# Value matmuls four heads at a time, eight probability buffers, w1 loaded in two stages, zero rows cleared once

## Chip, core and metric

One core of a Trainium2 chip runs the whole program. The metric is the device time of one execution in microseconds (us). TensorE is called PE, its weight loads PEld, VectorE DVE, ScalarE ACT, GpSimd POOL, and SyncE, which here only issues DMAs, SP.

## What is computed

A transformer layer on 1024 tokens of width 256: attention with 16 heads of width 16, then a mixture of 32 experts of which each token takes 4, and a shared expert.

```python
x = x + attn(layernorm(x), w_attn, w_proj)      # causal softmax, 16 heads of 16
h = rmsnorm(layernorm(x)) * norm_w
topk_w, topk_ids = top_k(softmax(h @ router_w.T), 4)
routed = sum_k topk_w[k] * (silu(g_k) * u_k) @ w2[id_k],   g_k, u_k = split(h @ w1[id_k])
out = x + layernorm(x) + routed + (silu(h @ sg) * (h @ su)) @ sd
```

All weights are f32. w1 is 8 MB, w2 4 MB.

## The kernel before

Tokens lie in 8 tiles of 128 (`TILES`). The program has four stretches. First the projections and the transposed stacks of queries and keys are made. Then comes attention. Then a tail in which the last tile is routed, the shared expert is computed and the tables for the experts are made. Last a loop over 63 blocks of 128 rows, one expert each, and the gathering of its results.

**Attention** is a list of steps written out by hand, one step per unit `u`, and the same list runs on every engine in order. There are `NB` = 96 units (`B_UNITS`). In tiles 0 to 3 a unit is two heads of one tile of queries (8 units per tile), in tiles 4 to 7 one head (16 units per tile). `B_FIRST[i]` is the first unit of tile i. In step u PE does, in this order: the key scores of unit u+1 (`score_keys`, L656, into one of two pairs of PSUM banks, after the exponentials of unit u-1 have read it); the scores by rows of some later tile, from which DVE takes the row maxima (`score_rows`, L592 and L595, two banks in turn; DVE L990); the values of unit u-1 (`sum_values`, L680); and small jobs for a finished tile (`pe_at`: transposes, projection, router). ACT takes the exponential of unit u (L888, L892) into one of `P_RING` = 4 buffers `probs`. POOL zeroes the part above the diagonal (`mask`, L514).

**Values.** A value matmul has 17 columns of weights (`v_ext`, 16 values and a one for the denominator) and 128 columns of probabilities. Head h writes PSUM partitions from 32 (h % 4), so four heads of a group of four fill the four strips of bank 6. Before the change two heads are done together: in tiles 0 to 3 those of one unit, in tiles 4 to 7 those of two units, in every second step. For each of the i+1 tiles of keys it issues the one head and then the other. Each f32 matmul stands in the profile as two MATMULs and two LDWEIGHTS.

**Finishing a tile.** When all values of tile i are summed, ACT copies bank 6 out (`o_sb`, L923) one step after `B_FIRST[i+1]`; PE waits for that copy (`o_copied`) before the first values of the next tile. Then PE and DVE and POOL and ACT pass the tile on: `o_turn`, `norm`, `y_turn`, `proj`, `residual`, `rstd`, `h`, `h_turn`, `logits`, `top`, `rank`, `slot`, each some steps after the one before. POOL then scatters the tile's rows to `xs_dram` in four indirect DMAs (L525). `xs_dram` holds for each expert a region of 1152 rows, filled from the front.

**Zero rows.** The last block of an expert is not full. When tile 6 is counted (`PAD_TILE`), DVE writes the row where each expert's rows so far end (`pad_i`, L1103), SP loads these into registers and writes 256 zero rows there for each of 32 experts (L419, 8 MB in all), and the scatters of tile 7 wait for all of it (`padded`). SP's load of the last eighth of w2 (L399) stands behind these writes.

**The tail.** DVE makes the table of the blocks (L1149 to L1163), two tables of positions (`positions`, L1126 to L1128, one half in step NB+2 and one after the shared expert's first results), the offsets (`w_off`, `x_row`, L1177 and L1178), the place of each pair (L1182 to L1189), `block_onehot` (L1195), and between these adds the shared expert's results (`add_shared`, L1170). PE computes the shared expert (`up` L732, `shared_out` L744). `shared_out(t)` waits for `add_shared(t-2)`. Only after `shared_out(7)` does PE turn the first loaded rows (L802). ACT computes one half of `block_row` (L936) before it copies the first turned rows (L947); POOL the other (L541). SP loads rows (L431) when `x_row` is there and all scatters have landed.

## Time and profile before

| what | value |
|---|---|
| median of 3 runs | 429.57 us (429.38 to 429.92) |
| span of the profiled execution | 429.3 us |
| PE busy | 364.9 us, 85% |
| DVE busy | 257.6 us, 60% |
| ACT busy | 174.9 us, 41% |
| POOL busy | 154.4 us, 36% |
| mean granted clock of PE | 0.934 of full speed |
| DMA | 50.66 MB |

The profiled execution is told by its span, from the first to the last instruction; no other time was taken of it. Busy shares are means over stretches with different limits, so they say little by themselves. A group of instructions has the sum of its busy time, the mean time of one, and the idle time before it.

### The profile page before, as it was taken

What the parts mean: (1) busy time and instruction counts of PE and PEld (TensorE: products, weight loads), DVE (VectorE), ACT (ScalarE), POOL (GpSimd) and SP (SyncE); (2) the same over time, 40 slices, a digit from 0 to 9 for tenths busy, and PEclk for the clock granted to TensorE, in tenths of its full rate; (3) what the DMA queues carried; (4) which work ended last, traced back from release to release, by engine and by line L of the source; (5) the groups of instructions that cost most, each with busy time, mean ns of one, the idle gap of its engine ahead of it and who ended that gap; (6) DMA issues with size and microseconds to landing.
All of it is one profiled execution on the core that took longest, in us unless ns stands there. A gap on an engine that the chain in (4) does not pass through costs nothing.

```text
span 429.3 us, 9260 instructions
## 1 busy us (share of the span) xinstructions
PE 364.9 (85%) x3270; PEld 264.9 (62%) x3271; DVE 257.6 (60%) x686; ACT 174.9 (41%) x313; POOL 154.4 (36%) x261
## 2 busy tenths in 40 slices
PE   1889877998999998999999997968999999999500
PEld 1566653344667766767787773547888888888300
DVE  4467666798886776577541315851555555555467
ACT  1456640143355454454466645122334334334100
POOL 4212210122345451522514351070555555555500
PEclk9999985599999999999999999896999999999955
DMA  7994000001020211102103068933355455444295
GB/s 223 361 350 148 0 2 1 0 3 52 26 76 30 84 38 52 50 2 63 38 18 122 14 227 291 313 108 106 123 152 164 149 159 158 147 153 140 88 309 179
DMA packets 43491, 50.66 MB, mean 118 GB/s; under 512 B 4160, under 2 KB 40160, under 8 KB 43456
## 3 DMA queue, kind: packets, MB, share of 16 engines
q1 hardware_dynamic: 38896, 37.73, 28.2%
q0 software_dynamic: 4560, 12.46, 8.6%
q8 instruction: 23, 0.38, 0.4%
q14 instruction: 12, 0.10, 0.1%
HBM read 28.08 MB, written 22.02 MB: 117 GB/s over the span
## 4 chain that ended last, share of the span: by engine, by line
PE 62%; DVE 16%; SPq 6%; DMA 5%; issue 4%; ACT 4%; POOL 2%; POOLq 0%; DVEq 0%; ACTq 0%
PE ps L824 14%; PE ps L680 13%; PE ps L592 7%; PE ps L835 6%; PE ps L656 5%; DVE row_max L990 4%; SPq L419 4%; DVE x_sb L1236 4%; PE ps L802 3%; PE ps L576 3%; ACT qk_tok L869 2%; PE ps L614 2%; PE ps L829 2%; PE ps L699 1%; SPq L416 1%
## 5 line engine op out<-in xcount | busy, mean ns | idle before, releaser
L990 DVE TENSOR_REDUCE row_max<-ps 128x1 f32<-128x512 f32 (+3 forms) x152 | 94.0, 656 | 25.6 <-PE ps L595 17.7
L549 POOL DMA_INDIRECT pair_dram<-ys_sb,row_i x63 | 60.6, 962 | 55.3 <-DVE ys_sb L1221 40.7
L680 PE MATMUL ps<-probs,v_ext 128*17 128x128 f32 x1152 | 74.9, 275 | 0.0
L514 POOL TENSOR_SCALAR_AFFINE_SELECT probs<-probs 128x128 f32<-128x128 f32 (+1 forms) x96 | 31.5, 332 | 105.0 <-ACT probs L892 56.0
L824 PE MATMUL ps<-w_sb,xs_feat 128*128 x252 | 68.2, 394 | 0.7 <-ACT xs_feat L947 0.3
L892 ACT ACTIVATE probs<-ps 128x640 f32<-128x640 f32 (+3 forms) x64 | 53.5, 864 | 36.1 <-PE ps L656 35.9
L592 PE MATMUL ps<-k_stack,q_stack 98*128 98x512 bf16 (+3 forms) x192 | 58.8, 353 | 10.3 <-DVE row_max L990 8.0
L680 PEld LDWEIGHTS ps<-probs,v_ext 128*17 128x17 f32 x1152 | 54.3, 97 | 18.0 <-issue 11.5
L824 PEld LDWEIGHTS ps<-w_sb,xs_feat 128*128 128x128 f32 x252 | 47.8, 195 | 12.2 <-issue 6.3
L656 PE MATMUL ps<-q_stack,k_stack 98*128 98x128 bf16 x576 | 47.6, 221 | 0.4 <-ACT probs L892 0.2
L525 POOL DMA_INDIRECT xs_dram<-h_tok,slot_i x32 | 33.1, 1033 | 30.2 <-DMA xs_dram<-zeros 16.7
L941 ACT ACTIVATE silu_sb<-ps 128x128 f32<-128x128 f32 x63 | 17.5, 278 | 64.8 <-PE ps L824 64.8
L656 PEld LDWEIGHTS ps<-q_stack,k_stack 98*128 98x128 bf16 x576 | 36.5, 99 | 10.5 <-issue 5.8
L1204 DVE COPY act_feat<-ps 128x128 f32<-128x128 f32 x63 | 18.4, 292 | 39.0 <-PE ps L829 38.9
L835 PE MATMUL ps<-w_sb,act_feat 128*128 x126 | 37.7, 382 | 0.0
L888 ACT ACTIVATE probs<-ps 128x256 f32<-128x256 f32 (+3 forms) x32 | 22.0, 703 | 33.2 <-PE ps L656 33.1
L592 PEld LDWEIGHTS ps<-k_stack,q_stack 98*128 98x128 bf16 x192 | 18.6, 100 | 26.4 <-DVE row_max L990 18.6
L1221 DVE COPY ys_sb<-ps 128x256 f32<-128x256 f32 x63 | 26.8, 425 | 12.4 <-PE ps L835 12.4
L802 PE MATMUL ps<-ident,xs_tok 128*128 128x128 f32 x126 | 24.9, 282 | 4.0 <-DMA xs_tok<-xs_dram 4.0
L947 ACT ACTIVATE xs_feat<-ps 128x256 f32<-128x256 f32 x63 | 24.3, 385 | 8.6 <-PE ps L802 5.4
L595 PE MATMUL ps<-future_b,ident_b 128*128 128x128 bf16 x128 | 26.9, 238 | 0.0
L614 PE MATMUL ps<-ident_b,qk_tok 128*98 128x128 bf16 x256 | 20.1, 233 | 6.2 <-ACT q_stack L876 2.9
(157 smaller groups left out, 456.9 us busy)
## 6 DMA issues: line engine op xcount, KB each, us to landing
w_sb<-in_L_ffn_w SPq DMA_DIRECT2D x2, 4096.0 KB, 25.0
xs_dram<-zeros SPq DMA_DIRECT2D x32, 256.0 KB
xs_tok<-xs_dram SPq DMA_DIRECT2D x63, 128.0 KB, 2.2
w_sb<-in_L_ffn_w SPq DMA_DIRECT2D x8, 512.0 KB
gathered<-pair_dram SPq DMA_DIRECT2D x8, 512.0 KB, 7.4
x_sb<-in_L_attn_x SPq DMA_DIRECT2D x4, 256.0 KB, 3.7
out_x<-x_sb SPq DMA_DIRECT2D x8, 128.0 KB, 2.9
pair_dram<-ys_sb,row_i POOLq DMA_INDIRECT x63, 2.7
```

Of the source, the lines that this page charges most:

```text
L514: pool.affine_select(out=v, in_=v, compare_op=ALU.is_ge, fill=0.0, base=0, pattern=[[0, len(heads)], [1, P]], channel_multiplier=-1).then_ ...
L525: pool.indirect_dma_start(xs_dram, bass.IndirectOffsetOnAxis(slot_i[:, i:i + 1], 0), h_tok[:, i // TOPK, :], None).then_inc(scattered, 16)
L549: pool.indirect_dma_start(pair_dram, bass.IndirectOffsetOnAxis(row_i[:, b:b + 1], 0), ys_sb[:, b % RING, :], None).then_inc(ys_stored[b % ...
L592: last = pe.matmul(ps[:, bank, n * kw:(n + 1) * kw], q_stack[0:ROWS, i, h, :], k_stack[0:ROWS, h, k0:k0 + kw], start=True, stop=not diagonal)
L614: last = pe.transpose(bank[:, h * P:(h + 1) * P], qk_tok[:, j % 2, 8 * g + h, :], ident_b[:, :])
L656: last = pe.matmul(ps[:, bank + at // 512, at % 512:at % 512 + P], k_stack[0:ROWS, h, jt * P:(jt + 1) * P], q_stack[0:ROWS, i, h, :], star ...
L680: last = pe.matmul(ps[c:c + VW, 6, (h // 4) * P:(h // 4 + 1) * P], v_ext[:, jt, h, :], p, start=(jt == 0), stop=(jt == i))
L802: last = pe.transpose(ps[:, 2 + n % 2, c * P:(c + 1) * P], xs_tok[:, r, c * P:(c + 1) * P], ident[:, :])
L824: last = pe.matmul(ps[:, n % 2, 0:D], xs_feat[:, r, c, :], w1_sb[:, bass.ds(at + c * EXPERTS * D, D)], start=(c == 0), stop=(c == DC - 1))
L835: pe.matmul(ps[:, 6 + n % 2, 0:D], act_feat[:, (r - 2) % RING, :], w2_sb[:, bass.ds(at, D)], start=True, stop=True).then_inc(down, 1)
L892: act.activation(probs[:, u % P_RING, 0:n], ps[:, bank:bank + 2, :].rearrange("p a q -> p (a q)")[:, 0:n], ACT.Exp).then_inc(exped, 1)
L990: dve.tensor_reduce(row_max[:, part, i, heads[0]:heads[-1] + 1], ps[:, 1 if a < EARLY else a % 2, 0:len(heads) * kw].rearrange("p (h k) -> ...
```

## The change

- `P_RING` is 8. The four new buffers (`probs_high`, 16 KB in each partition) lie where the second half of the second chunk of w1 will be. SP loads the other three quarters of w1 at the start; ACT issues the load of that quarter (2 MB) right after its last `o_sb` copy.
- Values are summed in groups of four heads (`value_groups`: two units in tiles 0 to 3, four in tiles 4 to 7). The keys of a group are cut into as many parts as it has units, one part per step, beginning in the step after its last unit. The last group is done in one part.
- So a tile ends later: its jobs stand 1 step later in tiles 0 to 3 and 3 steps later in tiles 4 to 6. Those of tile 7 stay.
- SP clears the first 128 rows of each expert's region once, at the start (4 MB in one DMA, ahead of w1). The rows of an expert begin behind them, and its first block, not its last, takes in the zero rows (`front_pad`). `pad_i`, the register loads and the 32 writes are gone; the first scatter of all waits for the clearing, tile 7 for nothing.
- The positions depend now on `front_pad`, which is known only after the last tile. Both halves of `pos_onehot` are therefore made behind the offsets, between the last `add_shared`, and the second `block_onehot` moves from t = 4 to t = 5.

```diff
-P_RING = 4
+P_RING = 8
+LATE = EXPERTS // 2
+def value_groups(units):
+    groups, u = [], 0
+    while u < len(units):
+        i, heads = units[u]
+        n = 4 // len(heads)
+        groups.append((i, list(range(u, u + n))))
+        u += n
+    return groups
...
+    for g, (i, of) in enumerate(GROUPS):
+        parts = 1 if g == len(GROUPS) - 1 else len(of)
+        for n in range(parts):
+            j0, j1 = (i + 1) * n // parts, (i + 1) * (n + 1) // parts
+            if j1 > j0:
+                values_at[of[-1] + 1 + n].append((g, j0, j1))
...
-        s = (B_FIRST[i + 1] if i + 1 < TILES else NB) + 1
+        s = B_FIRST[i + 1] + (2 if i < 4 else 4) if i + 1 < TILES else NB + 1
...
-    dve_fill = {s + 1: ("positions", 0, TILES // 2), s + 4: ("shared", 0), s + 6: ("shared", 1)}
+    dve_fill = {s + 4: 0, s + 6: 1}
...
+        probs_high = sb("probs_high", [P, P_RING // 2, T], F32, w1_at + (EXPERTS + LATE) * D * 4)
...
-            for c in range(DC):
-                sp.dma_start(w1_v[:, c, :, :], w1[:, c * P:(c + 1) * P, :].rearrange("e p n -> p e n")).then_inc(w1_loaded, 16)
+            fronts = xs_dram[0:ZERO_ROW, :].rearrange("(e r) d -> r e d", r=REGION)
+            sp.dma_start(fronts[0:P, :, :],
+                         zeros[:, :].unsqueeze(1).broadcast_to([P, EXPERTS, D])).then_inc(fronts_cleared, 16)
+            for c, count in ((0, EXPERTS), (1, LATE)):
+                sp.dma_start(w1_v[:, c, 0:count, :], w1[0:count, c * P:(c + 1) * P, :].rearrange("e p n -> p e n")).then_inc(w1_loaded, 16)
...
-            sp.wait_ge(pads_ready, 1)
-            pads = [sp.alloc_register(f"pad{n}") for n in range(8)]
-            for g in range(0, EXPERTS, 8):
-                sp.load(pads, pad_i[0:1, g:g + 8])
-                for n in range(8):
-                    row = sp.snap(pads[n], min_val=0, max_val=ZERO_ROW - 2 * P)
-                    sp.dma_start(xs_dram[bass.ds(row, 2 * P), :].rearrange("(k p) d -> p k d", p=P),
-                                 zeros[:, :].unsqueeze(1).broadcast_to([P, 2, D])).then_inc(padded, 16)
             load_w2(TILES - 1)
...
-                        if i // TOPK > PAD_TILE:
-                            pool.wait_ge(padded, 16 * EXPERTS)
+                        if i == 0:
+                            pool.wait_ge(fronts_cleared, 16)
...
+            def sum_values(g, j0, j1):
+                i, of = GROUPS[g]
+                if j0 == 0:
+                    pe.wait_ge(exped, of[-1] + 1)
+                    if B_UNITS[of[0]][1][0] == 0 and i:
+                        pe.wait_ge(o_copied, i)
+                for jt in range(j0, j1):
+                    if jt == i:
+                        pe.wait_ge(masked, of[-1] + 1)
+                    for u in of:
+                        for n, h in enumerate(B_UNITS[u][1]):
+                            at = 512 * n + jt * P
+                            c = 32 * (h % 4)
+                            last = pe.matmul(ps[c:c + VW, 6, (h // 4) * P:(h // 4 + 1) * P], v_ext[:, jt, h, :],
+                                             prob(u)[:, at:at + P], start=(jt == 0), stop=(jt == i))
+                if j1 == i + 1:
+                    last.then_inc(summed, len(of))
...
+                    if i == TILES - 1:
+                        act.dma_start(w1_v[:, 1, LATE:, :], w1[LATE:, P:2 * P, :].rearrange("e p n -> p e n")).then_inc(w1_loaded, 16)
...
             add_shared(0)
             add_shared(1)
-            positions(TILES // 2, TILES)
             dve.wait_ge(cols_turned, 1)
...
             for t in range(2, TILES):
-                if t in (3, 4):
+                if t in (3, 5):
...
+                if t in (4, 6):
+                    some = slice((t - 4) // 2 * (pairs // 2), (t - 2) // 2 * (pairs // 2))
+                    dve.tensor_tensor(pos_onehot[:, some, :],
...
                 add_shared(t)
```

## Rows read from the trace of the kernel before

**Rows 1.** The page: span, and 40 slices of 10.7 us.
```profile
span 429.3 us, 9260 instructions
...
PEclk9999985599999999999999999896999999999955
DMA  7994000001020211102103068933355455444295
```

**Rows 2.** Windows by attention tile: length, busy PE PEld DVE ACT POOL, PEclk, DMA share, GB/s.
```profile
78.06:90.09 12.03, 11.62 (x73) 4.43 (x71) 9.72 (x17) 2.97 (x9) 3.22 (x8) 0.69 0.01 3
90.09:105.66 15.57, 14.07 (x127) 7.64 (x125) 13.22 (x28) 6.80 (x14) 4.39 (x11) 1.00 0.12 36
105.66:123.80 18.14, 16.73 (x201) 11.46 (x199) 14.77 (x39) 8.46 (x14) 8.42 (x15) 1.00 0.18 53
123.80:142.97 19.17, 18.50 (x238) 13.79 (x237) 14.03 (x37) 10.45 (x14) 8.61 (x16) 1.00 0.17 56
142.97:170.73 27.76, 25.58 (x316) 17.79 (x314) 21.30 (x57) 13.05 (x22) 9.83 (x24) 1.00 0.14 45
170.73:198.46 27.73, 26.49 (x341) 19.07 (x340) 19.62 (x48) 14.36 (x22) 9.85 (x23) 1.00 0.14 40
198.46:226.86 28.40, 27.78 (x393) 21.70 (x392) 15.74 (x40) 16.25 (x22) 9.82 (x23) 1.00 0.12 39
226.86:253.23 26.37, 25.10 (x400) 21.36 (x398) 5.48 (x24) 17.61 (x21) 11.58 (x24) 1.00 0.25 80
```

**Rows 3.** Groups by line and form: busy us, mean ns of one, idle before.
```profile
L680 PE MATMUL ps<-probs,v_ext 128*17 128x128 f32 x1152 | 74.9, 275 | 0.0
...
L892 ACT ACTIVATE probs<-ps 128x1024 f32<-128x1024 f32 x16 | 15.7, 1024 | 6.1 <-PE ps L656 6.1
...
L789 PE MATMUL ps<-block_row,pos_onehot 128*128 128x63 bf16 x64 | 2.1, 193 | 0.0
```

**Rows 4.** Timeline: the shortest and a long block of value matmuls (start, us, count).
```profile
90.48 0.40 PE L680 MATMUL ps<-probs,v_ext 128*17 128x128 f32 x4
...
231.03 1.93 PE L680 MATMUL ps<-probs,v_ext 128*17 128x128 f32 x32
```

**Rows 5.** Chain of the stretch 84 to 92 us: start, us, what.
```profile
86.75 2.73 DMA q_stack<-neg_max
```

**Rows 6.** Timeline of the tail: start, us, instruction, idle before it and releaser.
```profile
270.04 0.17 DVE L1110 CAST slot_i<-slot_f 128x4 int32<-128x4 f32 x1
...
273.71 2.29 DVE L1128 TENSOR_TENSOR pos_onehot<-iota_row,place_f 128x2048 bf16<-128x2048 f32 x1
...
276.59 0.20 DVE L1178 CAST x_row<-ps 1x63 int32<-1x63 f32 x1
...
280.59 0.69 DVE L1116 TENSOR_TENSOR shared_act<-shared_sig,ps 128x512 f32<-128x512 f32 x1 [0.28 <-ACT shared_sig L915]
280.64 1.09 POOL L525 DMA_INDIRECT xs_dram<-h_tok,slot_i  x1 [16.65 <-DMA xs_dram<-zeros]
...
282.97 1.20 DVE L1195 TENSOR_TENSOR block_onehot<-iota_row,place_f 128x1008 bf16<-128x1008 f32 x1
...
284.21 1.98 ACT L936 ACTIVATE block_row<-block_onehot,partition 128x2016 bf16<-128x2016 bf16 x1 [3.72 <-DVE block_onehot L1195]
...
286.59 0.42 DVE L1170 TENSOR_TENSOR x_sb<-x_sb,ps 128x256 f32<-128x256 f32 x1 [0.44 <-PE ps L744]
288.28 16.04 SPq L431 DMA_DIRECT2D xs_tok<-xs_dram  x11
...
290.57 1.10 PE L802 MATMUL ps<-ident,xs_tok 128*128 128x128 f32 x4 [4.02 <-DMA xs_tok<-xs_dram]
...
292.01 2.07 PE L824 MATMUL ps<-w_sb,xs_feat 128*128 x4 [0.34 <-ACT xs_feat L947]
```

**Rows 7.** Windows of 2 us in the tail, columns as in rows 2.
```profile
290.00:292.00 2.00, 1.10 (x4) 0.58 (x4) 0.00 (x0) 0.67 (x2) 0.00 (x0) 0.57 0.65 191
...
294.00:296.00 2.00, 2.00 (x7) 1.54 (x6) 0.29 (x1) 0.66 (x2) 0.00 (x0) 0.50 0.06 19
```

More of the change, by code:

```diff
@@ L95, in layer @@
     NB = len(B_UNITS)
+    GROUPS = value_groups(B_UNITS)
     STEPS = NB + 10
@@ L104, in layer @@
     pool_at = [[] for _ in range(STEPS)]
+    values_at = [[] for _ in range(STEPS)]
+    for g, (i, of) in enumerate(GROUPS):
[4 more added lines that the diff above has]
+                values_at[of[-1] + 1 + n].append((g, j0, j1))
     early = {(j, point): [] for j in range(TILES + 1) for point in range(4)}
@@ L283, in layer @@
         count_i = small("count_i", [P, 2 * EXPERTS], I32)
+        front_pad = small("front_pad", [P, EXPERTS + 1], F32)
         nblk, nblk_end = small("nblk", [P, EXPERTS], F32), small("nblk_end", [P, EXPERTS], F32)
@@ L293, in layer @@
         pair_first = small("pair_first", [P, TILES * TOPK], F32)
+        row_of = small("row_of", [P, TILES * TOPK], I32)
         unused = small("unused", [P, MAX_BLOCKS], F32)
@@ L757, in _ @@
                     score_rows(a)
-                if 1 <= u <= NB:
-                    sum_values(u - 1)
+                for g, j0, j1 in values_at[u]:
+                    sum_values(g, j0, j1)
                 for what, i in pe_at[u]:
@@ L1119, in _ @@
             pairs = TILES * TOPK
-            def positions(t0, t1):
-                some = slice(t0 * TOPK, t1 * TOPK)
-                n = some.stop - some.start
-                dve.wait_ge(slots_ready, t1)
-                link(dve.tensor_scalar(place[:, some], slot_i[:, some], P - 1, None, ALU.bitwise_and))
-                link(dve.tensor_copy(place_f[:, some], place[:, some]))
-                dve.tensor_tensor(pos_onehot[:, some, :], iota_row[:, :].unsqueeze(1).broadcast_to([P, n, P]),
-                                  place_f[:, some].unsqueeze(2).broadcast_to([P, n, P]),
-                                  ALU.is_equal).then_inc(positions_ready, 1)
+            pairs = TILES * TOPK
             job("max_copy", 0)
@@ L1188, in _ @@
             link(dve.tensor_reduce(pair_first[:, :], pair_start[:, :, :], X, ALU.add))
-            link(dve.tensor_tensor(place_f[:, pairs:], place[:, pairs:], pair_first[:, :], ALU.add))
+            link(dve.tensor_tensor(row_of[:, :], slot_i[:, :], pair_first[:, :], ALU.add))
+            note(dve.tensor_scalar(place[:, 0:pairs], row_of[:, :], P - 1, None, ALU.bitwise_and))
+            link(dve.tensor_scalar(place[:, pairs:], row_of[:, :], 7, None, ALU.arith_shift_right))
+            link(dve.tensor_copy(place_f[:, :], place[:, :]))
             shared(3)
             for t in range(2, TILES):
-                if t in (3, 4):
-                    some = slice((t - 3) * (pairs // 2), (t - 2) * (pairs // 2))
+                if t in (3, 5):
+                    some = slice((t - 3) // 2 * (pairs // 2), (t - 1) // 2 * (pairs // 2))
                     dve.tensor_tensor(block_onehot[:, some, :],
```

75 lines of the change are left out of this document (33 added, 42 removed).

## The prediction

> **What bounds the kernel now.** I read the page first, for the span and for where PE is cold. The slices show PE's clock at full speed over attention and low in two places, before it and near slice 27, and DMA nearly idle from slice 5 on until the expert stage [rows 1]. Then I cut attention at the first exponential of each tile of queries, in eight windows [rows 2]. The reader is to compare PE's busy time with the length: 11.6 of 12.0, 14.1 of 15.6, up to 27.8 of 28.4 us. PE binds all eight, 175.2 us together. The second number to see is DVE: 0.85 of the window in tile 1, 0.81 in tile 2, but 0.55 in tile 6 and 0.21 in tile 7. So a faster PE has little room in the early tiles, where DVE's row maxima are next, and much in the late ones, where ACT is next (0.67 of tile 7). Then the groups give the share of the value matmuls, 74.9 us [rows 3]. Last the tail: it waits on another thing, the zero rows. POOL's first scatter of tile 7 sat idle 16.65 us for them, the rows are loaded at 288.28, and PE turns them at 290.57 after 4.02 us without work [rows 6].
>
> **Value matmuls.** Two blocks of different length give their price: 4 MATMULs take 0.40 us and 32 take 1.93 [rows 4]. The slope is (1.93 - 0.40) / 28 = 0.0546 us for each, and a block costs 0.18 us more, for filling and draining. There are 64 blocks: 1152 x 0.0546 + 64 x 0.18 = 74.4 us, which is the group's 74.9 [rows 3]. A MATMUL of 128 f32 columns that runs alone on the array must take twice the slope, 109 ns, if two strips now run at once. I take it that two do and that four will; then the slope is 0.0273. No row shows four strips. The lower bound is that. A nearer bound of what PE can issue is the table's matmuls: 64 with 63 columns in 2.1 us with a mean of 193 ns each, (2.1 - 0.19) / 63 = 0.030 each, with their loads [rows 3]. The upper bound is the present 0.0546, if a third and fourth strip only queue.
>
> The Trainium skill speaks against the gain: "TensorE: Matmul & The Clock Gate", section "Wait — 56ns, not 53.3ns?", puts the sequencer's work at some 62 ns per MATMUL when it decodes in software. By that the 1152 would take at least 71 us however many strips are used, and the change would only add blocks. The trace disagrees: the table's matmuls come every 30 ns and the value matmuls every 54.6 [rows 3, 4]; so I give it no chance of its own beside rival C.
>
> The blocks grow in number. Tile 0 has 4 groups of one block (8 before), tiles 1 to 3 have 8 (8), tiles 4 to 6 have 16 (8), tile 7 has 3 x 4 + 1 = 13 (8): 89 for 64, 25 x 0.18 = 4.5 us more. Streaming saves 1152 x 0.0273 = 31.4 us. PE is freed by 27.0 us; at 0.030 by 24.
>
> **By tile.** Tile i has 32 (i + 1) MATMULs, so streaming saves 0.87 (i + 1) us there; with the blocks the savings are 1.6, 1.7, 2.6, 3.5, 2.9, 3.8, 4.7 and 6.1. PE alone would leave 10.4, 13.8, 15.5, 15.7, 24.9, 23.9, 23.7 and 20.3 us [rows 2]. Now the next engine. DVE is in no window over 0.85 busy; since the values now come in every step and not in every second, I allow it 0.88, between the 0.85 seen and 1. Its floors are then 9.72 / 0.88 = 11.0, and 15.0, 16.8, 15.9, 24.2, 22.3. So tiles 0 to 3 become 11.0, 15.0, 16.8 and 15.9. In tile 7 ACT has 17.61 us of work, most of it 16 exponentials of 1.02 [rows 2, 3]; at 0.8 busy, between the 0.67 seen and 1, it needs 22.0. The sum is 11.0 + 15.0 + 16.8 + 15.9 + 24.9 + 23.9 + 23.7 + 22.0 = 153.3, a gain of 21.9.
>
> Three new or nearer waits are taken off. First `o_copied`: the copy of bank 6 now stands in the step in which PE wants to begin the next tile's values, with only one unit's keys and one or two row scores between. The copy and its two handovers take some 0.9 us against 0.7 to 0.8 of such work: 0.2 us for each of 7 tiles, 1.4. Second, the maxima of tile 1 travel through a DMA of 2.73 us [rows 5] that PE already meets on the chain; a shorter tile 0 doesn't shorten it, 0.3. Third, eight buffers are not looser than four, since a group holds four until its last part: ACT may not begin the unit after next group's first before that part is done. PE's key scores are bounded by the same exponential only two steps later, so I price it at nothing here and as a rival below. Attention gains 20.2. Behind a waiting PE stand the row scores, and for those waits DVE; behind a waiting ACT, POOL's masks, which have three steps more than before.
>
> **The start.** The 4 MB of zeros go ahead of w1 in SP's queue, and 2 MB of w1 leave it: 10 MB for 8. DMA is busy for three full slices and part of a fourth now [rows 1]; a quarter more would end it about 8 us later, near 48; SP's next DMA is the maxima's after 70 us, and the first scatter comes later still. Nothing. ACT's load of 2 MB starts near the end of attention, with the tail's 35 us in front of its use; its issue stands between `o_sb` and `y_copy`, where ACT waits for PE and DVE anyway. Nothing; if it held ACT for longer than that gap, the tail would pay it whole.
>
> **The tail.** The slots of tile 7 are made at 270.21. Without the wait the four scatters begin there. From the first scatter to the first load of rows it took 288.28 - 280.64 = 7.64 us [rows 6]: load at 278.0 in place of 288.28. That is 10 us, and almost none of it arrives, because the stall goes to DVE. `x_row` stays at 276.79, as PE's order sets it. Behind it DVE's list was done at 287.01 with `add_shared(7)`. The third `shared` started at 280.59 after 0.28 idle; the new list has some 0.6 us of small operations more ahead of it, so it ends at 281.6. From there to `add_shared(5)`, which `shared_out(7)` waits for, the list is four adds of 0.41, two `block_onehot` of 1.20 and one `pos_onehot` of 2.29 [rows 6]: 6.3 us without a gap, 288.0. PE does `shared_out(7)` and turns rows from about 288.6, for 290.57. ACT's `block_row` begins when the second `block_onehot` is done, 287.6, and holds it 1.98 us to 289.6, before it copies the first turned rows. The first expert matmul follows the first turn by 1.44 us as before (292.01 - 290.57): 290.05. Gain 2.0. The second `pos_onehot` runs to about 290.3, under this. Of PE's clock: it is at half speed from 290 to past 296, after the 4 us without work [rows 6, 7]. PE will now have short matmuls with gaps up to 2.2 us before, then the same start; I take the same cold stretch. If it stayed at full speed, 3 us more would be won; if it were cold from 284 on, 1 lost. So the tail lies between -5 and +0.
>
> **Sum.** 429.3 - 20.2 - 2.0 = 407.1 against the profiled span of 429.3; the median is 429.57, 0.3 above it: 407.4.
>
> **Rivals.**
> *A, four strips run and PE is freed (0.70).* The forecast, with its own range 401 to 413: it reaches from DVE at full room and a warm tail down to a slope of 0.030, 3 us, and a tail of nothing, 2.
>
> *B, the ring binds ACT (0.15).* In tiles 4 to 7 the first exponential of every second group waits for the last part of values, at the end of a step in which its scores were ready at the beginning. With 15 groups, and up to a step's rest of 0.6 us each, that is 9 us: 416. For it speaks ACT's load in tile 7; against it, ACT's 0.51 to 0.59 in tiles 4 to 6, which lets it catch up.
>
> *C, four strips run no faster than two (0.08).* Then nothing is streamed faster and 25 blocks are added: +4.5, less the tail's 2.0: 432, slower. It decides where the slope stays above (74.4 - 16.0) / 1152 = 0.0507. For it speaks that no row shows a third strip; against it, that two strips run at their full rate with no loss.
>
> *D, more than forecast (0.07).* DVE keeps up and PE's idle time in attention (9.3 us in the eight windows) shrinks too, since no block is twice a step's work: 397 to 401.
>
> The range reaches from D's edge over A and B: 400 to 418. I give faster by over 0.2% 0.91, within 0.2% (what a measurement of this kernel can tell from no change) 0.01, slower 0.08.
>
> **What will show it.** The group of value matmuls: still 1152, busy near 47 us; a block of 32 in some 1.05 us, not 1.93. If it is above 74, C holds. The eight windows at the lengths above, DVE at 0.85 or more in tiles 0 to 3. ACT's idle time behind PE's values: under 10 us in A, over 20 in B. The last tile's scatters right behind `slot_i`, no wait for zeros, the rows loaded some 8 us after it. PE's first turn of rows some 18.5 us after `slot_i` (20.5 now), released by `add_shared` and not by a DMA. The loop of blocks unchanged. The prediction would be wrong where steps shorter than the handovers of a finished tile make PE wait in its jobs, or where the sparse PE work of the tail costs its clock.

## The result, and the profile after

The change makes the kernel faster, by less than half of what was forecast.

| | before | after |
|---|---|---|
| median, range, runs | 429.75 us (429.38 to 430.01, 4) | 421.25 us (417.65 to 424.38, 4) |
| ratio, 95% interval | | 0.9756 [0.9714, 0.9798] |
| span of the profiled execution | 429.3 us | 415.7 us |
| PE, DVE, ACT, POOL busy | 364.9, 257.6, 174.9, 154.4 us | 343.1, 261.6, 174.8, 153.8 us |
| mean granted clock of PE | 0.934 | 0.925 |

421.25 lies above the range of 400 to 418. The gain is 8.5 us where 22 were forecast. A second set of six runs of the same kernel gave 422.46. Medians and ranges are over all executions; the ratios leave out those that took over 1.5% more than the quickest of their kernel (here the one of 424.38 us).

The two profiled executions differ by 13.6 us, more than the medians do. The miss of 13.85 us (421.25 - 407.4) is then made of three pieces:
- 8.6 us between the profiled spans (22.2 forecast, 13.6 found);
- 3.6 us because the profiled execution of after was the quickest of its four (417.65 against 421.25);
- 1.65 us because the time of this execution lies 1.95 us above its span, where the forecast took 0.3.

In all 90 executions of the kernels built from the change the time lies 1.7 to 1.95 us above the span. By this the profiled execution of before, with its span of 429.3, took some 431.1 us, an estimate (one with this span, in a later set, took 431.04). It was slower than the median of 429.57, and the 0.3 us of the forecast set two different executions side by side.

The page of after: the span and the slices, now 10.4 us each. They answer to [rows 1].
```profile
span 415.7 us, 9136 instructions
...
PEclk9999995569988999998999999999999999999955
```
The low clock ahead of attention is one slice longer (slices 7 to 9). Dips are new in slices 12, 13 and 19, inside attention; the dip near slice 27 of [rows 1] is gone.

The groups of the value matmuls (busy us, mean ns, idle before):
```profile
L703 PE MATMUL ps<-probs,v_ext 128*17 128x128 f32 x576 | 25.5, 285 | 0.3 <-ACT o_sb L947 0.3
L703 PE MATMUL ps<-probs_high,v_ext 128*17 128x128 f32 x576 | 25.2, 286 | 0.1
```
1152 as in [rows 3], now 50.7 us busy where they were 74.9.

The eight windows of attention, cut at the same exponentials as [rows 2] and with the same columns:
```profile
76.01:87.96 11.95, 11.87 (x64) 4.66 (x62) 9.60 (x17) 2.97 (x9) 3.22 (x8) 0.50 0.01 2
87.96:103.59 15.63, 13.02 (x122) 6.28 (x120) 12.85 (x27) 6.90 (x14) 4.24 (x11) 0.92 0.14 36
103.59:121.13 17.54, 14.72 (x192) 9.22 (x191) 14.60 (x38) 8.51 (x14) 7.56 (x15) 1.00 0.17 47
121.13:141.15 20.02, 19.01 (x243) 12.56 (x246) 14.44 (x38) 10.21 (x15) 8.41 (x16) 0.83 0.18 58
141.15:169.37 28.22, 23.23 (x316) 13.09 (x317) 22.44 (x59) 13.01 (x23) 11.09 (x25) 1.00 0.14 46
169.37:194.93 25.56, 23.65 (x330) 13.71 (x327) 18.27 (x39) 14.65 (x22) 9.79 (x23) 0.93 0.15 43
194.93:220.05 25.12, 22.95 (x382) 14.99 (x381) 14.88 (x38) 16.16 (x22) 9.79 (x23) 1.00 0.12 30
220.05:242.17 22.12, 20.31 (x401) 14.93 (x401) 7.60 (x32) 17.81 (x21) 9.93 (x23) 1.00 0.20 66
```
Together 166.16 us, for 175.17 before and 153.3 forecast. Tile 7 came out as forecast (22.12 for 22.0), the tiles ahead of it didn't. Tile 3 lasted 20.02 at a mean clock of 0.83, longer than before the change. Tile 4 lasted 28.22 at full clock, also longer than before, although PE had 2.4 us less to do. So two different things are wrong with the sum.

Where PE waits in attention (us in total, times, longest), of after and then of before:
```profile
PEld ps L620 <- DVE row_max L1016: 19.5, 35, 1.6
PE ps L620 <- DVE row_max L1016: 9.2, 19, 1.4
DVE h_tok L1108 <- ACT h_raw L924: 10.2, 7, 2.6
```
```profile
PEld ps L592 <- DVE row_max L990: 13.6, 31, 1.4
PE ps L592 <- DVE row_max L990: 5.2, 15, 1.2
DVE h_tok L1082 <- ACT h_raw L900: 3.8, 5, 2.0
```
PE waits 4.0 us more for DVE's row maxima (its weight loads, a row of their own, 5.9 more), and DVE itself 6.4 us more for `h_raw`, which stands in its list ahead of maxima. Neither engine is the bound by itself; they wait for each other by turns.

By places, the 13.6 us between the spans are: up to the first exponential 78.06 to 76.01, 2.05 us (not the change: pool_again below, the same program up to there, comes to it at 80.84); the eight windows 9.0; from the last window to the first expert matmul 38.78 to 36.23, 2.55; from there to the end 137.3 in both.

The tail of after, to be read against [rows 6]:
```profile
259.02 0.17 DVE L1133 CAST slot_i<-slot_f 128x4 int32<-128x4 f32 x1
259.48 1.10 POOL L553 DMA_INDIRECT xs_dram<-h_tok,slot_i  x1 [6.52 <-DVE slot_i L1133]
...
272.25 2.28 DVE L1223 TENSOR_TENSOR pos_onehot<-iota_row,place_f 128x2048 bf16<-128x2048 f32 x1
...
276.07 3.56 POOL L569 TENSOR_TENSOR block_row<-block_onehot,row_base 128x2016 bf16<-128x2016 bf16 x1 [11.69 <-DVE block_onehot L1217]
276.24 5.54 DVE L1223 TENSOR_TENSOR pos_onehot<-iota_row,place_f 128x2048 bf16<-128x2048 f32 x1
...
277.34 0.60 PE L826 MATMUL ps<-ident,xs_tok 128*128 128x128 f32 x4
...
279.56 0.28 ACT L967 ACTIVATE silu_sb<-ps 128x128 f32<-128x128 f32 x1 [1.02 <-PE ps L848]
...
282.36 0.27 DVE L1243 TENSOR_TENSOR act_sb<-silu_sb,ps 128x128 f32<-128x128 f32 x1
```
The scatter follows the slots directly, and PE turns the first rows 18.3 us after them, without a wait for a DMA. But the second `pos_onehot` takes 5.54 us, not 2.28. `silu_sb` is ready at 279.84, and DVE comes to it at 282.36.

### The profile page after: what moved, and what is told of

Same layout as the page of the kernel before. It is cut to its first block, busy times and chain, and to the rows that moved or that the text cites. A ratio compares the mean times of both kernels' runs of the same rounds, so it can differ in the third digit from the quotient of the medians.

```text
span 415.7 us, 9136 instructions
## 1 busy us (share of the span) xinstructions
PE 343.1 (83%) x3263; PEld 234.1 (56%) x3264; DVE 261.6 (63%) x687; ACT 174.8 (42%) x313; POOL 153.8 (37%) x262
## 3 DMA queue, kind: packets, MB, share of 16 engines
q1 hardware_dynamic: 32256, 31.43, 24.9%
## 4 chain that ended last, share of the span: by engine, by line
PE 63%; DVE 20%; ACT 6%; issue 4%; POOL 3%; DMA 3%; SPq 0%; POOLq 0%; ACTq 0%; DVEq 0%
PE ps L848 14%; PE ps L703 8%; PE ps L620 7%; PE ps L859 6%; PE ps L684 6%; DVE row_max L1016 4%; DVE x_sb L1264 4%; PE ps L604 3%; PE ps L826 3%; ACT qk_tok L893 3%; PE ps L756 2%; PE ps L642 2%; PE ps L723 2%; PE ps L853 2%; DVE pos_onehot L1223 2%
## 5 line engine op out<-in xcount | busy, mean ns | idle before, releaser
L620 PE MATMUL ps<-k_stack,q_stack 98*128 98x512 bf16 (+3 forms) x192 | 62.6, 369 | 14.2 <-DVE row_max L1016 12.2
L848 PE MATMUL ps<-w_sb,xs_feat 128*128 x252 | 66.1, 385 | 1.1 <-ACT xs_feat L973 0.5
L684 PE MATMUL ps<-q_stack,k_stack 98*128 98x128 bf16 x576 | 50.9, 227 | 1.1 <-DMA q_stack<-neg_max 1.0
L684 PEld LDWEIGHTS ps<-q_stack,k_stack 98*128 98x128 bf16 x576 | 38.1, 102 | 14.6 <-issue 8.9
L542 POOL TENSOR_SCALAR_AFFINE_SELECT probs<-probs 128x128 f32<-128x128 f32 (+1 forms) x48 | 15.9, 334 | 67.0 <-ACT probs L912 37.9
L916 ACT ACTIVATE probs<-ps 128x640 f32<-128x640 f32 (+3 forms) x32 | 26.8, 861 | 18.4 <-PE ps L703 11.2
L916 ACT ACTIVATE probs_high<-ps 128x640 f32<-128x640 f32 (+3 forms) x32 | 27.3, 864 | 8.8 <-PE ps L703 4.3
L542 POOL TENSOR_SCALAR_AFFINE_SELECT probs_high<-probs_high 128x128 f32<-128x128 f32 (+1 forms) x48 | 16.0, 335 | 37.0 <-ACT probs_high L916 24.4
L703 PE MATMUL ps<-probs,v_ext 128*17 128x128 f32 x576 | 25.5, 285 | 0.3 <-ACT o_sb L947 0.3
L703 PE MATMUL ps<-probs_high,v_ext 128*17 128x128 f32 x576 | 25.2, 286 | 0.1
```

The costliest lines, as they stand in the source:

```text
L542: pool.affine_select(out=v, in_=v, compare_op=ALU.is_ge, fill=0.0, base=0, pattern=[[0, len(heads)], [1, P]], channel_multiplier=-1).then_ ...
L620: last = pe.matmul(ps[:, bank, n * kw:(n + 1) * kw], q_stack[0:ROWS, i, h, :], k_stack[0:ROWS, h, k0:k0 + kw], start=True, stop=not diagonal)
L684: last = pe.matmul(ps[:, bank + at // 512, at % 512:at % 512 + P], k_stack[0:ROWS, h, jt * P:(jt + 1) * P], q_stack[0:ROWS, i, h, :], star ...
L703: last = pe.matmul(ps[c:c + VW, 6, (h // 4) * P:(h // 4 + 1) * P], v_ext[:, jt, h, :], prob(u)[:, at:at + P], start=(jt == 0), stop=(jt == i))
L848: last = pe.matmul(ps[:, n % 2, 0:D], xs_feat[:, r, c, :], w1_sb[:, bass.ds(at + c * EXPERTS * D, D)], start=(c == 0), stop=(c == DC - 1))
L916: act.activation(prob(u)[:, 0:n], ps[:, bank:bank + 2, :].rearrange("p a q -> p (a q)")[:, 0:n], ACT.Exp).then_inc(exped, 1)
```

## The experiments

A ratio is always to the kernel before, run on the same chip in the same set of runs. Its medians were 429.72, 431.04, 430.66 and 430.5 us in the four sets.

### The change in halves

**zeros_only** has the clearing of the fronts, `front_pad` and the new order of the tail, and the old values:
```diff
-P_RING = 8
-LATE = EXPERTS // 2
+P_RING = 4
+LATE = EXPERTS
-        s = B_FIRST[i + 1] + (2 if i < 4 else 4) if i + 1 < TILES else NB + 1
+        s = (B_FIRST[i + 1] if i + 1 < TILES else NB) + 1
-                for g, j0, j1 in values_at[u]:
-                    sum_values(g, j0, j1)
+                if 1 <= u <= NB:
+                    sum_values(u - 1)
```


> The kernel after with attention as before (four buffers, two heads at a time, w1 loaded whole at the start); only the zero rows, the positions and the block table as after. What the profile of after suggests: the last tile's scatters start right behind its slots, and from the last slot to the first expert matmul about 19.2 us in place of 21.8, so 2 to 3 us faster than before if the second pos_onehot, which took 5.5 us beside POOL's block_row, costs nothing later; if that operation holds the first block's act_sb for 3 us, the gain is 0 to 1 us (429 to 430). The rival, that the zero writes cost more than the wait they caused (8 MB of traffic beside the tail), expects 4 us or more.

Measured: 428.88 us (426.57 to 430.57, 10 runs), ratio 0.9975 [0.9946, 1.0004], so no gain that is clear of the noise. Its tail has the same pair as after:
```profile
285.34 3.56 POOL L568 TENSOR_TENSOR block_row<-block_onehot,row_base 128x2016 bf16<-128x2016 bf16 x1 [11.83 <-DVE block_onehot L1218]
285.50 5.54 DVE L1224 TENSOR_TENSOR pos_onehot<-iota_row,place_f 128x2048 bf16<-128x2048 f32 x1
```

**values_only** has the values by four heads, the ring of eight and the late quarter of w1, with the old zero rows and positions (so `pad_i`, the 32 writes and their waits are back).

> The kernel before with attention as after (four heads at a time, eight buffers, quarter of w1 late) and the zero rows and positions as before. If the attention part carries the gain, its windows are those of after, 9 us shorter than before. But the 8 MB of zero writes then start when tile 6 is counted, three steps later than before, and take 28 us: the tail would wait for them up to 10 us longer than in after, so 426 to 431, a gain of 0 to 3 us in all. If the writes are hidden anyway, 420 to 423 as after.

Measured: 429.21 us (425.53 to 435.31, 10 runs), ratio 0.9948 [0.9911, 0.9985]. The attention windows are those of after, but what they gain ends at the zero rows:
```profile
240.29 31.61 SPq L449 DMA_DIRECT2D xs_dram<-zeros  x32
...
275.50 1.10 POOL L555 DMA_INDIRECT xs_dram<-h_tok,slot_i  x1 [23.94 <-DMA xs_dram<-zeros]
...
284.68 1.09 PE L828 MATMUL ps<-ident,xs_tok 128*128 128x128 f32 x4 [10.55 <-DMA xs_tok<-xs_dram]
```
POOL idles 23.94 us for them, where it idled 16.65 before [rows 6], and PE 10.55, where it idled 4.02. What follows: alone, zeros_only is worth 0.25%, which the noise covers, and values_only 0.5%; together they are worth 2.4%. The old zero rows would have taken nearly all that faster values give, so the values need the other half. The zero rows' half is worth more by itself than zeros_only shows: zeros_pool_waits below gains 1.2%, and the stretched table hides the rest in zeros_only.

### The stretched table in the tail

**pool_waits** lets POOL begin its half of `block_row` only when both halves of `pos_onehot` are made:
```diff
             pool.wait_ge(blocks_ready, 2)
+            pool.wait_ge(positions_ready, 2)
             pool.wait_ge(shared_up, 4)
```


> The kernel after, but POOL waits for both pos_onehot before it computes its half of block_row. If POOL's block_row is what stretches the second pos_onehot from 2.3 to 5.5 us, that operation takes 2.3 again, the first act_sb comes about 3 us earlier and the time falls by 2 to 3 us against after; block_row then ends 2 us or more ahead of the table's matmuls. If the 5.5 us have another cause, the operation stays at 5.5 us and the time is that of after or 2 us more.

Measured: 414.91 us (414.46 to 418.35, 4 runs), ratio 0.9664 [0.9606, 0.9722].
```profile
275.32 2.28 DVE L1224 TENSOR_TENSOR pos_onehot<-iota_row,place_f 128x2048 bf16<-128x2048 f32 x1
277.74 3.56 POOL L570 TENSOR_TENSOR block_row<-block_onehot,row_base 128x2016 bf16<-128x2016 bf16 x1 [14.41 <-DVE pos_onehot L1224]
278.95 0.29 DVE L1244 TENSOR_TENSOR act_sb<-silu_sb,ps 128x128 f32<-128x128 f32 x1 [0.69 <-ACT silu_sb L968]
```
Both tables take 2.28 us, and DVE waits for `silu_sb` instead of keeping it waiting. The time fell by 6.3 us where 2 to 3 were expected.

**pool_again** and **after_again** are this kernel and the changed kernel once more, side by side, six runs each, and **zeros_pool_waits** is the same added line on zeros_only.

> The kernel pool_waits, unchanged, on the same chip as after_again. The stretched pos_onehot is 3.3 us, so 3 us less than after_again; the 6.3 us between the two so far would then hold another 3 us of the chip and of PE's clock.

> The kernel after, unchanged, timed on the same chip as the next three. 419 to 423, with a mean granted clock of 0.91 to 0.925.

> The kernel zeros_only with POOL waiting for both pos_onehot ahead of its block_row. If the stretched operation hid what the removed wait for the zeros had won, this is 3 us faster than zeros_only, about 425.5 to 426.5; if the gain was lost elsewhere, 428 to 429 as zeros_only.

Measured: pool_again 421.86 us (415.57 to 423.37), after_again 422.46 us (419.67 to 427.18), ratio 0.9779 [0.9728, 0.983] for the latter and none on record for the former. Their means are 420.6 and 422.8, 2.2 apart where 3 were expected. Four of pool_again's six executions ran at a mean clock of 0.896 to 0.908; the two at 0.921 and 0.932 took 418.88 and 415.57. zeros_pool_waits 425.43 us (423.85 to 427.31), ratio 0.9883 [0.9844, 0.9922], which doesn't overlap zeros_only's interval and is 3.4 us less. So much of pool_waits' first 6 us was the run and not the line. The cleaner measure is the stretch from the first expert matmul to the end of each profiled execution. It is 137.3 us in after and 137.4 in after_again, 135.1 in pool_waits and in pool_again; 139.2 in zeros_only and 135.0 in zeros_pool_waits. The stretched table costs 2.2 us in after. In zeros_only it costs 4.2, since PE there falls to half clock at about 292, right behind DVE's delay.

### The parts and the later jobs

**one_part** does each group at once, and the jobs of a tile stand again where they stood before the change:
```diff
-        parts = 1 if g == len(GROUPS) - 1 else len(of)
+        parts = 1
-        s = B_FIRST[i + 1] + (2 if i < 4 else 4) if i + 1 < TILES else NB + 1
+        s = (B_FIRST[i + 1] if i + 1 < TILES else NB) + 1
```


> The kernel after, but each group's values in one part, in the step after its last unit, and the jobs of a finished tile at their old steps. 32 blocks of value matmuls in place of 89, so 57 x 0.18 = 10 us less of PE's time, at the price of blocks of up to 64 matmuls (1.9 us) in every fourth step. If PE's time binds attention, 5 to 9 us faster than after; if DVE's list binds, within 2 us of after in tiles 0 to 5 and 1 to 3 us faster in tiles 6 and 7; if evenness matters, slower than after.

Measured: 420.28 us (415.68 to 420.88, 5 runs), ratio 0.9757 [0.9717, 0.9797]. Tiles 0 to 6 took 136.4 us instead of 144.0, tile 4 alone 24.70 instead of 28.22. Tile 7 took 25.79 instead of 22.12 and gave half of it back. In all, the time is that of the change. ACT's exponentials wait 15.5 us for value blocks in attention of after (rows of L703), and not at all in one_part. The parts and the later jobs cost time in tiles 0 to 5, above all in tile 4, and the parts win it in tile 7.

**late_jobs** therefore keeps the parts in tiles 6 and 7 only, and the jobs as in the change; **mixed** also brings the jobs of tiles 0 to 5 forward:
```diff
-        parts = 1 if g == len(GROUPS) - 1 else len(of)
+        parts = 1 if g == len(GROUPS) - 1 or i < 6 else len(of)
```
```diff
-        s = B_FIRST[i + 1] + (2 if i < 4 else 4) if i + 1 < TILES else NB + 1
+        s = B_FIRST[i + 1] + (1 if i < 6 else 4) if i + 1 < TILES else NB + 1
```
Both have the line of pool_waits.

> The kernel pool_waits, with the values of tiles 0 to 5 in one part (as in one_part, whose windows 3 and 4 were 3 us shorter each than in after) and of tiles 6 and 7 in four parts (as in after, whose window 7 was 3.7 us shorter than in one_part). By windows: 11.2 + 15.6 + 17.4 + 17.1 + 24.7 + 24.7 + 25.1 + 22.1 = 157.9 for 164.7 in pool_waits, so 408 to 412. If the difference of the windows came from where PE's clock happened to fall, it is 413 to 417.

> The kernel mixed (values of tiles 0 to 5 in one part) with the jobs of a finished tile at the later steps of after (1 and 3 steps later). If the loss of after against mixed lies in its number of blocks, the time stays at that of mixed, 408 to 411. If it lies in the later jobs, 412 to 415 as pool_waits.

> The kernel late_jobs, unchanged: pool_waits with the values of tiles 0 to 5 in one part, and nothing else changed. If the number of blocks is the loss, 3 us or more under pool_again; if the later jobs are, within 1 us of it.

Measured: mixed 409.41 us (407.31 to 411.48, 4 runs), ratio 0.9519 [0.9448, 0.9589]; late_jobs 412.05 (408.98 to 416.14, 5 runs), 0.9496 [0.9405, 0.9587]; late_jobs_again 412.71 (410.48 to 416.75, 6 runs), 0.9583 [0.9538, 0.9627]. late_jobs_again's 412.71 is 9 us under pool_again's 421.86 in the same set, but four of pool_again's executions had the low clocks named above. Its other two average 417.2, and the five of late_jobs_again at 0.919 and more average 412.3, so the one part in tiles 0 to 5 is worth some 5 us. What the later jobs cost isn't settled: the medians put mixed 3 us ahead of late_jobs, but its ratio lies between those of late_jobs and late_jobs_again, and the intervals overlap.

Tile 4 can be read at like clocks. At full or nearly full clock, after takes 28.22, one_part 24.70 and mixed 25.12 (one_part, mixed):
```profile
139.54:164.24 24.70, 19.44 (x295) 13.36 (x292) 20.80 (x56) 13.03 (x22) 9.81 (x24) 1.00 0.13 38
```
```profile
138.17:163.29 25.12, 19.85 (x294) 13.70 (x292) 21.18 (x57) 13.02 (x22) 9.81 (x24) 0.99 0.15 50
```
With a half-clock stretch of 3.4 us in it, it takes 26.60 with the later jobs and 26.23 without (late_jobs_again, and late_turn below, whose list is that of mixed here):
```profile
139.32:165.92 26.60, 21.69 (x291) 14.59 (x291) 19.89 (x53) 12.96 (x23) 10.66 (x24) 0.94 0.15 49
```
```profile
136.71:162.94 26.23, 21.61 (x299) 15.11 (x296) 21.03 (x57) 13.19 (x23) 9.69 (x23) 0.93 0.11 30
```
So parts and later jobs together cost 3.5 us here (28.22 - 24.70), the later jobs 0.4 of it and the parts the rest; the half-clock stretch costs 1.5. one_part and mixed are at what the forecast gave tile 4 (24.9). mixed beats both kernels and has the lowest median of those that do all the work.

### The row maxima

**half_max** is the changed kernel with maxima over half of the keys; **mixed_half_max** is mixed with the same cut:
```diff
-                                  ps[:, 1 if a < EARLY else a % 2, 0:len(heads) * kw].rearrange("p (h k) -> p h k", h=len(heads)),
+                                  ps[:, 1 if a < EARLY else a % 2, 0:len(heads) * kw].rearrange("p (h k) -> p h k", h=len(heads))[:, :, 0:kw // 2],
```


> The kernel after, but DVE takes each row maximum over the first half of the columns of its bank only (work left out: the maxima are of half the keys). Takes some 50 us from DVE's 94 us of maxima and nothing from PE. If DVE's list is what PE now waits for in tiles 0 to 5, these windows shrink by 8 to 14 us together, PE's wait for row_max (28.7 us summed over both PE rows) falls under 10, and the time is 405 to 412. If PE is held by its own blocks and clock, the windows stay within 2 us of after, 419 to 422.

> The kernel mixed with each row maximum over half the columns only (work left out, as in half_max). What DVE still costs: if DVE binds tiles 0 to 5 of mixed as it did those of after, these windows fall by 10 to 14 us together and the time is 396 to 400; if mixed has freed PE so that its own blocks bind, the fall is under 6 us.

Measured: half_max 405.4 us (404.01 to 408.24, 4 runs), ratio 0.9439 [0.9387, 0.949]; mixed_half_max 394.38 (392.56 to 394.79, 4 runs), 0.914 [0.9068, 0.9212]. Each is some 15 us under the kernel it comes from. PE's waits for the maxima in attention fell from 28.7 to 16.9 us over both rows, not under 10 as expected, and the eight windows shrank by 13.7 us (14.8 in mixed_half_max, where at most 14 were expected). Tiles 0 and 4 of half_max:
```profile
74.30:82.72 8.42, 8.00 (x65) 3.61 (x63) 6.22 (x17) 2.96 (x9) 3.21 (x8) 0.87 0.01 3
...
130.25:156.54 26.29, 22.63 (x316) 13.03 (x309) 16.50 (x58) 13.00 (x23) 10.97 (x25) 1.00 0.16 50
```
and tile 4 of mixed_half_max:
```profile
129.48:151.96 22.48, 19.14 (x296) 13.42 (x294) 15.53 (x57) 12.91 (x22) 9.97 (x24) 1.00 0.12 35
```
Tile 0 falls from 11.95 to 8.42, but its clock rose from 0.50 to 0.87, and warm_start below reaches 9.07 at full clock with whole maxima; so most of this is the clock. At full clock on both sides, tile 2 takes 16.32 for 17.54, tile 3 17.33 for 17.80 and tile 5 23.34 for 24.07 (the latter two of pool_again). In tile 4 of half_max DVE is 0.63 busy and PE 0.86, and the window is still 26.29. There the order of the lists binds, as only with the parts and the later jobs gone does it become 22.48. half_max shows no half clock in attention after 76.5 us, so its 16 us are not DVE's time alone: at the price below about half goes with the clock.

**max_first** puts the maxima of a step ahead of the jobs in DVE's list (with the line of pool_waits):
```diff
             for u in range(STEPS):
-                for what, i in dve_at[u]:
-                    job(what, i)
                 if u < NB:
                     for a in a_at[u]:
                         maximum(a)
+                for what, i in dve_at[u]:
+                    job(what, i)
```


> The kernel pool_waits, but in each step DVE takes its row maxima before the small jobs of the finished tile, where it did them behind. If PE's wait for the maxima comes from the jobs that stand ahead of them in DVE's list, that wait (38 us over both PE rows in pool_waits) falls by half and attention gains 2 to 5 us, unless the later jobs make PE's own jobs wait as much. If DVE is short of time as a whole, the sum of waits stays and the time is within 2 us of 415.

Measured: 439.84 us (438.37 to 442.24, 4 runs), ratio 1.0228 [1.0158, 1.0299], 25 us over pool_waits. The window of tile 1, and the waits:
```profile
89.96:113.71 23.75, 18.35 (x122) 8.61 (x121) 12.94 (x26) 6.95 (x14) 4.39 (x11) 0.64 0.09 23
```
```profile
DVE row_max L1017 <- PE ps L621: 28.0, 23, 3.2
DVE row_max L1017 <- PE ps L624: 25.2, 31, 3.7
```
Neither branch of the expectation came true. The wait has turned round (these rows are of the whole execution; pool_waits has 4.4 and 10.3 in them). Now DVE stands at the maxima until PE has scored, while jobs that are ready stand behind it, and PE waits at the jobs. The same work takes 8 us more in one tile. Part of that is PE's clock, 0.64 here; at the price found below, some 11 of the 25 us go with it. The order of DVE's list is worth about as much as the time of its maxima.

### PE's clock

**warm_start** adds four short matmuls after each row score ahead of attention, with the line of pool_waits. **keep_warm** is mixed with 16 short matmuls ahead of PE's wait at `h_turn`. **late_turn** is mixed with `h_turn` one step later in tiles 0 to 2.
```diff
             for a in range(EARLY, A_LAST[2] + 1):
                 score_rows(a)
+                for _ in range(4):
+                    pe.matmul(ps[:, 5, 0:P], ident_b[:, :], ident_b[:, :], start=True, stop=True)
```
```diff
                 elif what == "h_turn":
+                    for _ in range(16):
+                        pe.matmul(ps[:, 7, 0:P], ident_b[:, :], ident_b[:, :], start=True, stop=True)
```
```diff
-        y, proj, norm, h, h_turn, logits, rank = (2, 4, 6, 8, 9, 11, 13) if spread else (1, 2, 3, 4, 4, 5, 7)
+        y, proj, norm, h, h_turn, logits, rank = (2, 4, 6, 8, 9, 11, 13) if spread else (1, 2, 3, 4, 5 if i < 3 else 4, 6 if i < 3 else 5, 7)
```


> The kernel pool_waits with four spare bf16 matmuls of 128 columns behind each of the row scores ahead of step 0 (results unused), where PE now waits for DVE at half clock. If PE's clock comes back for this work, it is at full speed 8 to 15 us earlier, tile 0's window falls from 11.9 to 8.5 to 10 us, and the time by 2 to 4 us. If DVE sets the pace of tile 0 also, the window stays at 11 us or more and the time at 415 or more.

> The kernel mixed with 16 spare bf16 matmuls of 128 columns (0.9 us, results overwritten) ahead of each of the 8 waits for h_tok, where PE waits up to 1.3 us. If the half-clock stretches of 3 to 7 us in attention come from PE's pauses there, and cost half their length, the mean granted clock rises from 0.93 to 0.94 or more in all runs and the time falls by 1 to 3 us in spite of the added 4 to 5 us of matmuls that the waits don't cover. If these pauses don't matter to the clock, the time rises by 2 to 5 us.

> The kernel mixed with h_turn and logits of tiles 0 to 2 one step later. PE waited up to 1.5 us for h_tok in these tiles. If these waits are lost time, 1 to 3 us faster than mixed (406 to 408); if PE then waits for the same DVE list at its row scores or at rank, within 1 us of mixed.

Measured: warm_start 417.37 us (415.37 to 420.23, 4 runs), ratio 0.9703 [0.9625, 0.9781]; keep_warm 412.93 (410.81 to 413.94, 4), 0.9569 [0.9492, 0.9647]; late_turn 411.7 (408.44 to 413.42, 4), 0.9564 [0.9483, 0.9646]. The first window of warm_start, for the 11.95 us at half clock in after:
```profile
76.73:85.80 9.07, 7.40 (x62) 2.96 (x59) 8.73 (x17) 2.96 (x9) 3.21 (x8) 1.00 0.01 1
```
It won 2.9 us there, as expected, and the time didn't follow: three half-clock stretches of 6.8 to 10.2 us came later on, at 100.8, 121.3 and 162.3, where pool_waits has one such stretch, of 6.8. The other two won nothing: keep_warm is 3.5 us above mixed and late_turn 2.3, and keep_warm's mean clock is mixed's. Filling the waits at `h_turn` does not keep the clock.

Which side takes the clock can be read by setting the profiles side by side. These are the slices of values_only, zeros_only and half_max (attention begins in slice 8 and ends in slice 23 or 24; values_only dips anew in slices 10 and 11, the other two don't):
```profile
PEclk9999997578799999999999998967999999999955
```
```profile
PEclk9999997599999999999999999898999999999955
```
```profile
PEclk9999997699999999999999998989999999999955
```
With the old values (before, zeros_only, zeros_pool_waits) PE is at full clock from 85.5 us on to the end of attention. With four heads a group and whole maxima, each of the 13 profiles has at least one stretch at half clock in attention after 91 us. With the same values and half the maxima (half_max, mixed_half_max) none has one after 78 us. So the faster values bring the lower clock, and they do so only beside DVE's whole maxima. Which of PE's pauses matters, no experiment here says.

What the clock costs can be read by setting windows of one list side by side. In attention after and pool_again run the same program. Its stretches at half clock fell at other places (tiles 2, 3 and 5 of pool_again):
```profile
108.30:128.23 19.93, 17.40 (x192) 11.51 (x191) 14.78 (x38) 8.51 (x14) 7.55 (x15) 0.83 0.14 41
128.23:146.03 17.80, 16.21 (x243) 11.04 (x246) 14.26 (x38) 10.21 (x15) 8.40 (x16) 1.00 0.20 65
...
174.23:198.30 24.07, 22.16 (x330) 13.09 (x327) 18.18 (x39) 14.60 (x22) 9.76 (x23) 1.00 0.15 44
```
Tile 2 costs 19.93 at 0.83 and 17.54 at 1.00, tile 3 20.02 at 0.83 and 17.80 at 1.00, tile 5 25.56 at 0.93 and 24.07 at 1.00. A stretch of 6.8 us at half clock costs 2.2 to 2.4 us, one of some 3.5 us 1.5. The length of a stretch is the window's length times twice the missing clock, as 2 x 0.17 x 20.02 = 6.8. It also goes with how one kernel can take 417.65 us once (clock 0.925) and 422.47 the next time (0.911).

## Why the prediction was wrong, step by step

**Four strips run: right.** The shortest blocks and the longest one of after give the price again (start, us, count):
```profile
99.23 0.41 PE L703 MATMUL ps<-probs,v_ext 128*17 128x128 f32 x8
...
242.17 1.94 PE L703 MATMUL ps<-probs_high,v_ext 128*17 128x128 f32 x64
```
(1.94 - 0.41) / 56 = 0.0273 us for each MATMUL, and 0.19 for a block: 1152 x 0.0273 + 89 x 0.19 = 48.4. The group's 50.7 is 2.3 more; a block that falls into a half-clock stretch is longer (16 MATMULs take 0.63 us at 116.52 and 1.06 at 121.95). The 62 ns of the Trainium skill ("TensorE: Matmul & The Clock Gate", section "Wait — 56ns, not 53.3ns?") don't bind. Rival C, four strips no faster, is out.

**Tile 7: right. The ring: half right.** 22.12 for 22.0, with ACT 0.81 busy for the 0.8 allowed, and one_part shows that the parts are needed there. But ACT's waits for PE's values in attention are 15.5 us (11.2 and 4.3), between A's under 10 and B's over 20, where the text had "I price it at nothing here".

**The start: right in its price of nothing.** **The tail: right up to the first expert matmul.** It gained 2.55 us there for 2.0, by the steps named: slots, scatter, rows turned 18.3 us after the slots for 18.5, with DVE's list in between.

**"The second `pos_onehot` runs to about 290.3, under this": failed.** It was costed by the row of one that ran alone, 2.29 us [rows 6]. It now stands beside POOL's 3.56 us of `block_row`, and takes 5.54: the one after the other, nearly. The Trainium skill, "SBUF — State Buffer", section "Who interferes with whom", says that a DVE instruction with two inputs in SBUF contends with a GpSimd instruction that reads SBUF; the trace agrees (5.54 = 2.28 + 3.26), and pool_waits, which parts the two, has both at their own length. Before the change an add of 0.42 with an input in PSUM stood beside `block_row`, and it wasn't longer. This took 2.2 us. It fell in the stretch for which "I take the same cold stretch" stands: PE was at full clock there in after, which the text had put at 3 us, and the two cancelled to the 137.3 us of both.

**The windows of tiles 0 to 6: failed.** 144.0 us for a forecast of 131.3, which is more than the 8.6 us by which the spans miss: 166.16 - 153.3 = 12.9 (the eight terms as printed in the forecast add to 153.2), less the 1.7 that were priced for two waits, is 11.2 too much in attention; the start gave 2.05 and the tail 0.55 unforeseen. The step that failed is that a window is the larger of PE's time and DVE's over 0.88, at the clock of before. Three things are wrong or missing in it:
- *Clock: a term put at nothing.* Attention of before was at full clock from 85.5 on; after was at half clock until 90.6 and in two stretches more, of 6.8 and 3.4 us. By the windows above these two cost 2.2 and 1.5 us, and the first window, all of it at half clock for 0.69 before, some 0.5 more (an estimate: late_jobs_again has 11.62 at 0.70 for 11.95): 4.2 us. The text kept the clock for the tail alone, and read it as full over attention, where [rows 2] already has tile 0 at 0.69. In the runs behind the median it costs more, since their clock is lower (0.915 on the mean, 0.925 in the profile); by after's own four executions, 0.4 us for each us at half clock, that is about 3 of the 3.6 us. Over the 90 executions of the 17 sets, each set against its own mean, 1 us more at half clock goes with 0.29 us more time (correlation 0.94). Every run of after (0.906 to 0.925 at first, 0.898 to 0.920 in the second set) lies under every run of before (0.930 to 0.946).
- *The parts and the later jobs.* They were priced at 0.18 us a block, by PE's time. The sum of the windows was 164.7 in pool_again and 159.05 in mixed, and both have 21 us of attention at half clock, so parts and later jobs together cost 5.6 us, 3.5 of them in tile 4. How this splits over the other tiles is not settled: late_jobs_again has 159.4, but half as much half clock. The ways in which a part costs more than its own time are argued in part. One is seen on the chain that ended last in tile 4 of after: a part of the values, and behind it the exponential that waited for it (4.3 us of such waits in tile 4, none in one_part). This is rival B's mechanism, ahead of tile 7:
```profile
161.45 0.61 PE ps L703 x16
...
162.14 0.30 ACT probs_high L916
```
  The other is that each part puts PE's row scores, and so DVE's maxima, behind one more block; no run separates the two.
- *"I allow it 0.88".* In tiles 0 to 4 DVE came to 0.80, 0.82, 0.83, 0.72 and 0.80. No single share holds: in tile 0 of warm_start, at full clock, it is 0.96 (8.73 of 9.07), and in tile 3 of mixed, at full clock and in one part, 0.81 (17.05 us for the 15.9 forecast). PE waits for the maxima and DVE for the jobs' operands, and each wait is handed to the other. DVE is still a bound, as was said: maxima of half the length win 16 us in half_max and 15 in mixed_half_max, a part of it by the clock. But max_first shows that the handover weighs as much as the work.

The clock's 4.2 and the 5.6 of parts and jobs leave 1.4 of the 11.2 us for the last, which wasn't measured by itself.

Both things that the text named as what would make it wrong came to pass, in other places than it looked: "steps shorter than the handovers of a finished tile make PE wait in its jobs" in tile 4, and sparse PE work that costs its clock, in attention and not in the tail. The first had been given no price and no chance, the second a price for the tail alone.

What stays open: which pauses of the new list lower PE's clock. The longest next to the fall in tile 2 of after was 1.23 us, PE's wait for `h_tok` from 118.95 on, and filling such pauses changed nothing (keep_warm).

## What to carry to other kernels

Where two engines hand small pieces to each other in fixed lists, a faster step on one is worth what the handovers let through: forecast such windows by the share that the next engine really reaches in its worst window, price each added piece by the waits behind it, and look for the few steps where the new order pays (here the last two tiles) before applying it to all. When a table or copy is moved on one engine, look at what the others do in the new place. Before forecasting to 1%, read the granted clock of every run: its spread is a term of the sum, and emptier time on PE may be charged again as a lower clock.

## What the runs showed of the hardware

- Four column strips of PE take f32 matmuls side by side: 27.3 ns per MATMUL of 128 columns with its weight load in after, for 54.6 with two strips in before. A block of them costs 0.19 us beside. No run has one strip alone.
- DVE's compare of two SBUF operands (128x2048, f32 to bf16) takes 2.28 us alone (pool_waits) and 5.54 beside a 3.56 us GpSimd instruction that reads SBUF (after, zeros_only). The GpSimd instruction keeps its 3.56.
- PE fell to half clock in the midst of work, after a stretch that was 0.64 busy with no pause over 1.3 us (length, then PE's busy time first and its clock behind the engines; of after):
```profile
100.00:104.00 4.00, 2.15 (x20) 1.02 (x20) 3.13 (x7) 2.41 (x5) 1.95 (x5) 1.00 0.52 133
...
112.00:116.00 4.00, 3.53 (x43) 2.12 (x43) 3.36 (x7) 1.42 (x3) 2.90 (x5) 1.00 0.19 67
116.00:120.00 4.00, 2.54 (x40) 1.23 (x37) 2.34 (x7) 1.80 (x3) 2.07 (x5) 1.00 0.51 132
120.00:124.00 4.00, 3.66 (x34) 2.43 (x35) 2.64 (x5) 2.10 (x4) 2.38 (x4) 0.66 0.11 37
124.00:128.00 4.00, 4.00 (x37) 2.16 (x39) 2.86 (x11) 1.02 (x1) 0.40 (x1) 0.50 0.09 33
```
It is at 1.2 GHz (0.50) for 6.8 us although it is then wholly busy, and returns to 2.4 GHz at 128.1. The stretch at 100 was emptier than the one at 116 and no fall came right behind it.
